# A sparse-attention block on eight cores: another order of work in the first projection stage

### Which function is being tuned?

```python
x = x + sparse_attention(layernorm(x))      # 32 heads of 8, 8 key heads; the stage that is changed
x = x + ffn(layernorm(x))                   # weights cut to three values
x = x + attention_b(layernorm(x))           # 16 heads, 4 key heads, linear bias
x = x + ffn(layernorm(x))

def sparse_attention(x):                    # 1024 positions, 256 channels, for each core
    q, k, v = split(x @ w_qkv)
    kb, vb = blocks_of_16(k) + k_pos, blocks_of_16(v) + v_pos
    ck = relu(kb @ k_cw1 + k_cb1) @ k_cw2 + k_cb2      # compressed keys
    cv = relu(vb @ v_cw1 + v_cb1) @ v_cw2 + v_cb2      # compressed values
    ck, cv = concat(mem_ck, ck), concat(mem_cv, cv)
    csim = where(cmask, q @ ck.T * SCALE, NEG)
    c_out = softmax(csim) @ cv
    sel_vals, sel_idx = top_k(softmax(mean_over_group(csim)), 8)
    rq, rk = rope(q), rope(k)
    f_out = softmax(rq @ gathered(rk, sel_idx + own).T) @ gathered(v)
    s_out = softmax(windowed(rq @ rk.T)) @ v           # windows of 64
    gates = sigmoid(x @ w_gate + b_gate)
    return (gates[..., 0] * c_out + gates[..., 1] * f_out + gates[..., 2] * s_out) @ w_out
```

### Which lines change?

In `project_a` the compression of keys and values moves ahead of the query groups: its copies, its transposes and first products run before query group 1, and its last products before group 3. GpSimd finishes the parts of one query group before it begins the next, and ScalarE's casts are in another order to go with it. The fourth group is cut after the compressed keys and values, and its write is issued after the loads of unit 0; the block's end waits for the landing of no query write but the first two (SyncE waits for the other two before it loads unit 4, in `attention_a`). The gates' exponential comes right after the gate projection, the addition of 1 goes to GpSimd, and the reciprocal of 768 columns at the block's end becomes one of 96 columns for each unit, behind the last fine maximum of the unit in `attention_a`. The parts of groups 2 and 3 lie in a tile that later holds weights. The renamed steps of the `Steps` lists and the plain changes of context are left out below.

```diff
@@ -214,7 +215,7 @@
...
-        split = m.sb("p1_split", [P, 4, 6, GRP], BF16)
+        split = m.sb("p1_split", [P, 2, 6, GRP], BF16)
@@ -335,7 +339,7 @@
...
-                                 split[:, i]).then_inc(A["s_qd"][f], 16)
+                                 parts(i)).then_inc(A["s_qd"][f], 16)
@@ -348,15 +352,13 @@
...
-                write_queries(3)
...
+                write_queries(3)
...
-                for f in range(2):
-                    sp.wait_ge(A["s_qd"][f], 32)
@@ -395,11 +397,9 @@
...
-                for i in range(2):
...
-                    te.wait_ge(act.sem, act.at(0, f"vk{i}1"))
-                    te.wait_ge(dve.sem, dve.at(0, f"g{i}1"))
-                    queries(i)
+                te.wait_ge(act.sem, act.at(0, "vk01"))
+                te.wait_ge(dve.sem, dve.at(0, "g01"))
+                queries(0)
@@ -408,15 +408,16 @@
...
-                queries(2)
+                te.wait_ge(act.sem, act.at(0, "vk11"))
+                te.wait_ge(dve.sem, dve.at(0, "g11"))
+                queries(1)
...
-                te.wait_ge(dve.sem, dve.at(0, "s1"))
-                queries(3)
+                te.wait_ge(dve.sem, dve.at(0, "ks1"))
+                queries(2)
@@ -424,6 +425,9 @@
...
+                te.wait_ge(dve.sem, dve.at(0, "s1"))
+                queries(3)
@@ -440,42 +444,54 @@
...
+                sc.wait_ge(dve.sem, dve.at(0, "g11"))
+                g = GT[:].rearrange("p u t c -> p (u t c)")
+                nc.scalar.activation(g, g, ACT.Exp, scale=-1.0).then_inc(s_gate, 1)
...
-                def plain(i):
+                def plain_high(i):
...
-                    nc.scalar.copy(split[:, i, 0, :], bank(Q_BANK[i])).then_inc(act.sem, 1)
+                    nc.scalar.copy(parts(i)[:, 0, :], bank(Q_BANK[i])).then_inc(act.sem, 1)
...
+                def plain_middle(i):
...
-                    nc.scalar.copy(split[:, i, 1, :], qres[:, i % 2, :]).then_inc(act.sem, 1)
...
-                def roped(i):
+                    nc.scalar.copy(parts(i)[:, 1, :], qres[:, i % 2, :]).then_inc(act.sem, 1)
...
+                def roped_high(i):
...
-                    nc.scalar.copy(split[:, i, 3, :], tcos[:, i % 2, :]).then_inc(act.sem, 1)
+                    nc.scalar.copy(parts(i)[:, 3, :], tcos[:, i % 2, :]).then_inc(act.sem, 1)
...
+                def roped_middle(i):
...
-                    nc.scalar.copy(split[:, i, 4, :], rres[:, i % 2, :]).then_inc(act.sem, 1)
+                    nc.scalar.copy(parts(i)[:, 4, :], rres[:, i % 2, :]).then_inc(act.sem, 1)
...
-                plain(0)
+                plain_high(0)
...
-                plain(1)
-                roped(0)
-                plain(2)
-                roped(1)
+                plain_middle(0)
+                plain_high(1)
+                roped_high(0)
+                roped_middle(0)
...
-                plain(3)
-                roped(2)
...
-                sc.wait_ge(dve.sem, dve.at(0, "g11"))
-                g = GT[:].rearrange("p u t c -> p (u t c)")
-                nc.scalar.activation(g, g, ACT.Exp, scale=-1.0).then_inc(s_gate, 1)
-                roped(3)
+                plain_middle(1)
+                plain_high(2)
+                roped_high(1)
+                roped_middle(1)
+                plain_middle(2)
+                roped_high(2)
+                plain_high(3)
+                roped_middle(2)
+                plain_middle(3)
+                roped_high(3)
+                roped_middle(3)
@@ -542,33 +558,30 @@
...
-                    nc.vector.tensor_tensor(split[:, i, 2, :], qres[:, i % 2, :], split[:, i, 1, :],
+                    nc.vector.tensor_tensor(parts(i)[:, 2, :], qres[:, i % 2, :], parts(i)[:, 1, :],
...
+                ve.wait_ge(s_kvr, 16)
+                for lo in (HA, 0):
+                    nc.vector.tensor_copy(kvh[:, lo:lo + HA],
+                                          kvr[:, :, DA * lo:DA * (lo + HA)].rearrange("r t (h d) -> r h t d", d=DA)
+                                          ).then_inc(dve.sem, 1)
...
+                ve.wait_ge(s_w["comp"], 11 * 16)
+                for kind in range(2):
...
+                    ve.wait_ge(pe.sem, pe.at(0, f"ct{kind}"))
+                    nc.vector.tensor_tensor(xT[:, kind], bank(CT_BANK + kind).rearrange("p (h r) -> p h r", h=HA),
+                                            pos[:, kind].unsqueeze(2).broadcast_to([P, HA, NBLK]),
+                                            ALU.add).then_inc(dve.sem, 1)
...
-                ve.wait_ge(s_kvr, 16)
-                for lo in (HA, 0):
-                    nc.vector.tensor_copy(kvh[:, lo:lo + HA],
-                                          kvr[:, :, DA * lo:DA * (lo + HA)].rearrange("r t (h d) -> r h t d", d=DA)
-                                          ).then_inc(dve.sem, 1)
...
-                ve.wait_ge(s_w["comp"], 11 * 16)
-                for kind in range(2):
...
-                    ve.wait_ge(pe.sem, pe.at(0, f"ct{kind}"))
-                    nc.vector.tensor_tensor(xT[:, kind], bank(CT_BANK + kind).rearrange("p (h r) -> p h r", h=HA),
-                                            pos[:, kind].unsqueeze(2).broadcast_to([P, HA, NBLK]),
-                                            ALU.add).then_inc(dve.sem, 1)
...
-                rope_products(3)
-                plain_low(3)
@@ -588,11 +601,8 @@
...
-                g = GT[:].rearrange("p u t c -> p (u t c)")
-                ve.wait_ge(s_gate, 1)
-                nc.vector.tensor_scalar(g, g, 1.0, None, ALU.add).then_inc(s_gate, 1)
-                ve.wait_ge(s_gate, 2)
-                nc.vector.reciprocal(g, g).then_inc(s_gate, 1)
+                rope_products(3)
+                plain_low(3)
@@ -616,25 +626,25 @@
...
-                    nc.gpsimd.tensor_tensor(rres[:, i % 2, :], tcos[:, i % 2, :], split[:, i, 3, :],
+                    nc.gpsimd.tensor_tensor(rres[:, i % 2, :], tcos[:, i % 2, :], parts(i)[:, 3, :],
...
-                    nc.gpsimd.tensor_tensor(split[:, i, 5, :], rres[:, i % 2, :], split[:, i, 4, :],
+                    nc.gpsimd.tensor_tensor(parts(i)[:, 5, :], rres[:, i % 2, :], parts(i)[:, 4, :],
...
-                roped(0)
-                roped(1)
-                roped_parts(0)
-                roped(2)
-                roped_parts(1)
-                roped(3)
-                roped_parts(2)
-                roped_parts(3)
+                po.wait_ge(s_gate, 1)
+                g = GT[:].rearrange("p u t c -> p (u t c)")
+                nc.gpsimd.tensor_scalar(g, g, 1.0, None, ALU.add).then_inc(s_gate, 1)
+                for i in range(3):
+                    roped(i)
+                    roped_parts(i)
...
+                roped(3)
+                roped_parts(3)
@@ -837,6 +847,8 @@
...
+                    if u == UA // 2:
+                        sp.wait_ge(A["s_qd"][1], 32)
@@ -1313,6 +1325,8 @@
...
+                        ve.wait_ge(A["s_gate"], 2)
+                        nc.vector.reciprocal(GT[:, u, :], GT[:, u, :]).then_inc(A["s_gate"], 1)
@@ -1370,6 +1384,7 @@
...
+                    po.wait_ge(A["s_gate"], 3 + u)
@@ -1406,9 +1421,13 @@
...
+    late = m.sb("w_late", [P, (2 * HID + FC * D + 2 * D)])
+    of = lambda lo, n, k: late[:, lo:lo + n].rearrange("p (k c) -> p k c", k=k)
...
-        "wfc": m.sb("wfc", [P, 2, HID]), "wproj": m.sb("wproj", [P, FC, D]),
-        "w_out": m.sb("w_out", [P, 2, D]), "w_o": m.sb("w_o", [P, 2, D]), "b_o": m.sb("b_o", [P, D]),
+        "late": late[:].bitcast(BF16).rearrange("p (n s c) -> p n s c", n=2, s=6),
+        "wfc": of(0, 2 * HID, 2), "wproj": of(2 * HID, FC * D, FC),
+        "w_out": of(2 * HID + FC * D, 2 * D, 2), "w_o": m.sb("w_o", [P, 2, D]), "b_o": m.sb("b_o", [P, D]),
```

More of the change, by code:

```diff
@@ L123, in sparse_buffers @@
         "s_qd": [sems(f"a_queries_written{f}") for f in range(2)],
+        "s_gate": sems("a_gate_steps"),
         "s_cmp": sems("a_compressed_keys_written"), "s_vc": sems("a_compressed_values_written"),
@@ L255, in project_a @@
         s_kd = sems("p1_keys_written")
-        s_gate = sems("p1_gate_steps")
+        s_gate = A["s_gate"]
         s_cls = sems("p1_cleared")
@@ L260, in project_a, with parts @@
         pe = Steps(sems("p1_pe_steps"), ["T00", "T01", "T10", "T11", "TM00", "TM01", "TM10", "TM11",
-                                         "K0", "KS0", "K1", "KS1", *q_pe[0], *q_pe[1], "ct0", "ct1", *q_pe[2],
-                                         "h0", "h1", *q_pe[3], "ck", "cv"])
+                                         "K0", "KS0", "K1", "KS1", *q_pe[0], "ct0", "ct1", *q_pe[1], "h0", "h1",
+                                         *q_pe[2], "ck", "cv", *q_pe[3]])
         act = Steps(sems("p1_act_steps"), ["T00", "T01", "T10", "T11", "vk00", "vk01", "vk10", "vk11",
-                                           "kh0", "kh1", *q_act[0], "km0", "km1", *q_act[1], "rh0", "rm0",
-                                           *q_act[2], "rh1", "rm1", "relu0", "relu1", *q_act[3], "rh2", "rm2",
```

(24 more changed lines are left out.)

### What did one profiled run look like?

The page is one execution under the profiler, slowest core; times in us unless marked ns, Lnnn a source line. Parts: engine busy times, 40 slices in busy tenths (PEclk is TensorE's granted clock), DMA queues, the critical chain, the costliest instruction groups (busy, mean ns, idle before and its releaser), DMA issues. The chain is left out here.

```text
span 780.8 us, 19896 instructions; the slowest of 8 cores (771.5 to 780.8 us)
## 1 busy us (share of the span) xinstructions
PE 648.4 (83%) x6504; PEld 358.5 (46%) x6504; DVE 504.6 (65%) x1142; ACT 382.0 (49%) x715; POOL 112.7 (14%) x217
## 2 busy tenths in 40 slices
PE   2990367999999999999999998689575899998667
PEld 2540332645545454554545444368433345453156
DVE  3475699777878888787876663054555877772042
ACT  1232600455666667666666678522141166566521
POOL 3044750020201202120020202100100000000000
PEclk9885556789999999999999999899878699999979
DMA  7745351411323333332310000080004103000000
GB/s 171 161 117 140 66 87 30 74 38 32 58 53 47 65 93 56 90 57 54 46 45 5 3 4 2 22 172 10 0 14 106 50 1 89 7 2 2 1 0 28
DMA packets 29201, 40.89 MB, mean 52 GB/s; under 512 B 11136, under 2 KB 21728, under 8 KB 27520
## 3 DMA queue, kind: packets, MB, share of 16 engines
q1 hardware_dynamic: 29040, 39.59, 24.4%
q0 software_dynamic: 64, 0.03, 0.1%
HBM read 29.14 MB, written 5.77 MB: 45 GB/s over the span
## 5 line engine op out<-in xcount | busy, mean ns | idle before, releaser
L1126 ACT ACTIVATE A_probs<-A_psum 128x512 f32<-128x512 f32 x384 | 218.8, 602 | 119.8 <-PE A_psum L1029 65.3
L1208 DVE TENSOR_REDUCE A_max<-A_psum 128x1 f32<-128x512 f32 (+3 forms) x304 | 186.8, 653 | 40.0 <-PE A_psum L955 23.0
L950 PE MATMUL A_psum<-K,Q 128*128 128x512 bf16 (+3 forms) x384 | 116.7, 347 | 10.5 <-DVE A_max L1208 8.3
L2278 DVE TENSOR_REDUCE B_max<-B_psum 128x1 f32<-128x512 f32 x128 | 81.0, 685 | 22.7 <-PE B_psum L2126 21.6
L1029 PE MATMUL A_psum<-Q,K 128*128 128x512 bf16 x256 | 93.9, 386 | 2.0 <-ACT A_probs L1126 1.9
L2260 ACT ACTIVATE B_probs<-B_psum 128x512 f32<-128x512 f32 x128 | 72.0, 596 | 43.9 <-PE B_psum L2126 43.2
L1069 PE MATMUL A_psum<-A_probs,Vf 128*32 128x256 f32 x1024 | 72.7, 391 | 0.0
L950 PEld LDWEIGHTS A_psum<-K,Q 128*128 128x128 bf16 x384 | 35.1, 99 | 67.6 <-issue 53.1
L1204 DVE TENSOR_REDUCE A_max<-A_psum 128x4 f32<-128x512 f32 x64 | 41.3, 686 | 22.5 <-PE A_psum L940 22.5
L2126 PE MATMUL B_psum<-B_Kb,B_Q 128*128 128x512 bf16 (+3 forms) x128 | 46.3, 361 | 9.2 <-PEq L1776 6.3
L2126 PE MATMUL B_psum<-B_Q,B_Kb 128*128 128x512 bf16 (+3 forms) x128 | 42.6, 339 | 5.5 <-ACT B_probs L2260 4.9
(11 more groups left out here) (286 smaller groups left out, 1121.0 us busy)
## 6 DMA issues: line engine op xcount, KB each, us to landing
Q<-qd SPq DMA_DIRECT2D x48, 128.0 KB
Q<-A_biasT SPq DMA_DIRECT2D x8, 512.0 KB, 4.4
qd<-p_split SPq DMA_DIRECT2D x4, 768.0 KB, 4.5
Qc<-qd SPq DMA_DIRECT2D x48, 64.0 KB
B_Dk<-in_b_dk SPq DMA_DIRECT2D x8, 384.0 KB
K<-kd SPq DMA_DIRECT2D x48, 48.0 KB
B_Q<-qbd SPq DMA_DIRECT2D x24, 64.0 KB, 2.3
X<-in_x SPq DMA_DIRECT2D x4, 256.0 KB, 4.1
```

The source lines that it names most:

```text
L950: last = nc.tensor.matmul(o[:, g, :], Q[p][:, 0, g0 + g, P * t:P * t + P], K[p][:, 0, PAD + lo:PAD + lo + n], start=(g == 0), stop=True, s ...
L1126: nc.scalar.activation(probs[:, k % NP, :], psum[:, SCORE_BANK + k % SCORES, :], ACT.Exp, scale=SCALE_A).then_inc(s_p, 1)
L1208: op = nc.vector.reduce_max(dst, src[:, 0:ng * n].rearrange("p (g k) -> p g k", g=ng), AX)
L2278: nc.vector.reduce_max(mx[:, kh, g, qt:qt + 1], src, AX).then_inc(s_rf, 1)
```

### How long did it take before?

| | |
|---|---|
| time, median of 3 runs | 776.81 us (776.46 to 779.22) |
| profiled execution, its own time | 782.3 us |
| span of its slowest core (core 3) | 780.8 us; all cores 771.5 to 780.8 us |
| busy: PE, DVE, ACT, POOL | 648.4, 504.6, 382.0, 112.7 us |
| last DMA issue of the first block ends | 77.38 us |
| first instructions of the second block | 77.94 us |
| PE busy between 60 and 70, 70 and 80 us | 0.00, 1.44 us |

### What happened to the run time?

The kernel now needs 0.61% less time.

| | before | changed | |
|---|---|---|---|
| time, median of 6 runs each, one chip | 776.96 us | 773.38 us | ratio 0.9939, interval 0.9918 to 0.996 |
| the same two kernels on a second chip | 782.27 us (13 runs) | 775.22 us (4 runs) | ratio 0.9897, interval 0.9847 to 0.9948 |
| profiled run, its own time | 782.3 us | 773.51 us | |
| median span of the cores of its profile | 774.7 us | 768.6 us | |
| median span of cores with a mean granted clock of 0.91 or more, second chip | 774.4 us (49 cores) | 767.8 us (24 cores) | -6.6 us |

A forecast was written before the change was run, and what follows sets the result against it. The prediction took SyncE's DMA issues to set the first block's end, with TensorE idle there. From 776.8 us it took 4.5 for the block and added 1.0 for the reciprocals: 773.3 us, range 769.5 to 777.5.

The forecast's parts named there:

- the place of the last query write: End of the first block: the last query write costs 0.5 us of SyncE issue either way.
- Term 1: First block's end: some 4.5 us sooner, 3.1 us from an earlier group 1 and 1.4 us from closed gaps.
- two gaps in SyncE's issues: SyncE's queue: 0.7 us lost ahead of the third query write and 0.7 ahead of the compressed keys, 1.4 us regained.
- group 1's share: First block, GpSimd: group 1's last part ends at 53.1 instead of 56.2 us, so 3.1 us gained.
- Term 2: Attention, VectorE: reciprocals of about 0.6 us for each of 8 units, charged 1 us in all.
- The landing of the last write isn't what ends last: First block's end: the last query write is issued ahead of 6.8 us of unit 0's loads, so its landing isn't last.
- the long reciprocal: First block's end: the reciprocal, over at 70.64 us, isn't what ends last; 4.95 us over 8 units.
- The strongest way to a slower kernel: Unit 0's loads land no sooner, 4.5 us lost; reciprocals hold TensorE 0.6 us each; near 781.5 us; slower by over 0.5%: 0.07.

### Why was the prediction right, and where its sizes were off?

The prediction was 773.3 us from three terms: 4.5 us off the first block, 1.0 us lost in the attention, nothing for the rest. Measured were 773.38 us (before 776.96), a ratio of 0.9939 with an interval of 0.9918 to 0.996. Below, "cores of the higher clock" are those with a mean granted clock of TensorE of 0.91 or more, and their spans are medians; query groups are counted from 0 as the kernel cuts them. The direction and the main mechanism held. The first term was about 2 us too small and the second 1 us too large, and one step, that the place of the last query write changes nothing, was wrong. That the number came out within 0.1 us is luck: the terms as measured sum to more than the slowest core's time shows.

**The main cause.** The end of the first block is a queue of DMA issues on SyncE, 16.6 us long with gaps of 1.8 us in all, which starts when the second query write (group 1) has landed. Before, GpSimd rotated group 2 ahead of cutting group 1's parts. With the change group 1's last part is done 4.8 us sooner on cores of the higher clock (31.7 against 26.9 us after SyncE's first write of token rows), and the queue of issues starts 4.8 us sooner. Putting only GpSimd's old order back into the changed kernel, with one pair of ScalarE's casts exchanged, cost 5.4 of the 6.6 us that the whole change is worth on such cores (773.15 us against 774.4 before and 767.8 changed; the first of them on another chip, where before took 774.35). That run overstates the share of the order, since it started the queue 6.4 us later than the changed kernel does, and 1.6 later than the kernel before; what it shows is that the time follows the start of the queue.

**But the order alone isn't enough.** With the new order of GpSimd and ScalarE alone, cores took 771.75 us, 2.6 below before: SyncE, free sooner, stood 2.6 us for the compressed keys. In the changed kernel the compressed keys are ready when SyncE comes to them (a gap of 0.1 us), and the early start reaches the end of the block. The order without the early compression gave 2.6 us, the early compression (with the gates' part and the last write's new place) without GpSimd's order 1.2, and all of it 6.6: two waits of one queue, of which the later one counts. No run had the early compression without the gates' part and the new place of the last write, so its own share of the rest isn't measured.

**Term 1, the block's end, put at 4.5 us: too small.** It was summed from 3.1 us for group 1 and 1.4 us for two gaps in SyncE's issues, 0.7 us each. Group 1 gave 4.8. The stretch behind it shrank by 2.0 to 2.3 us, not 1.4. The two gaps were 1.8 us on cores of the higher clock, and 1.6 of them closed. The prediction said that the last query write costs 0.5 us of issue either way. That holds of its own issue, but not of its place: put back ahead of unit 0's loads in the changed kernel, it made the second block open 0.9 us later. SyncE was held 0.2 to 0.4 us for group 3, and the six loads of Q behind that write took 3.21 us to issue instead of 2.10 (core 6 of each). The prediction had no term for the issues of the compressed keys, which took 5.8 us instead of 4.7 and ate 1.1 us of the gain.

The size of group 1's share was worked out from the profile's slowest core, which before had a granted clock of 0.81 between 30 and 60 us, while cores 0 and 1 had 1.00 until 50 us: eight query matmuls took 4.49 us on core 3 and 3.70 on core 0 of the same profile. I read such durations as the kernel's and carried them into the estimate. That is a part of the miss and not all of it: on cores of the lower clock group 1's last part came 3.9 us sooner (33.8 against 29.95 us), still 0.8 more than the 3.1 predicted.

**Term 2, the reciprocals in the attention, put at 1.0 us: too large.** They take 746 ns each and 6.0 us in all. With the gates' part alone the time didn't move (ratio 1.0007, 0.9981 to 1.0033), an interval too wide to tell 1 us from nothing; the traces are finer. From the write of unit 1's maxima to that of unit 6's, cores of the higher clock took 228.2 us before, 228.4 with the gates' part alone, and 228.0 and 227.0 in two profiles of the changed kernel. TensorE is busy for nine tenths there and VectorE has slack, which would explain it; no run tested that reason.

**"The landing of the last write isn't what ends last": right.** With that write put back in its place and waited for, cores of the higher clock took 768.1 us; in its place but not waited for, 768.55, and the second block opened at the same time in both, 47.4 us after SyncE's first write of token rows. Neither did the long reciprocal hold the block's end: it ended at 70.64 us on core 3, SyncE's last load at 77.38.

**The strongest way to a slower kernel** (loads that land no sooner, and each reciprocal holding a bank) didn't happen in either half: the first product of unit 0's keys and queries, which waits for unit 0's loads to land, began 7.5 to 8.1 us sooner, the first bias rows were written 6.5 to 6.8 us sooner, and the stretch with the reciprocals took no longer.

**Why 773.4 all the same.** On cores of the higher clock the change is worth 6.6 us, or 0.9915; the median time of the slowest core fell by 3.6 us, and the ratio gives 4.7 with an interval from 3.1 to 6.4 us, which nearly reaches it. On a second chip the ratio was 0.9897. In the runs in which no core was of the lower clock, the kernel before took 777.79 to 779.12 us (three runs, two chips) and the changed one 770.26 to 773.6 (seven runs, two chips): 5.2 us between the medians. How much of the rest is the pairs of cores at the lower clock is not settled, as the clocks of the first chip's timed runs of before aren't on record. The two misses of the sum (about 2 us too little gain, about 1 us too much cost, worked out) point the same way and would have put the time near 770 us; the slowest core's time hid them.

### What carries over to other kernels?

When a block ends with a queue of DMA issues, find what lets the queue start and each thing that it waits for on its way, and move all of them: here one alone showed only until the next wait. An engine that serves several groups should finish the group that a write waits for before it touches the next. And before durations are carried from a profile into an estimate, look at the granted clock of that core in that stretch and at another core.

### What did the runs show of the hardware?

**A pair of cores at 0.81 of the full clock.** The windows of the kernel before from 20 to 40 us, on core 0 and on core 3; after the busy time of each engine stand the granted clock of TensorE, the DMA share and the GB/s. Core 0:

```profile
20.00:40.00 20.00, 18.86 (x58) 9.50 (x56) 11.22 (x19) 5.34 (x11) 2.06 (x3) 1.00 0.72 156
```

and core 3:

```profile
20.00:40.00 20.00, 20.00 (x56) 9.87 (x55) 9.44 (x16) 4.97 (x10) 1.80 (x3) 0.85 0.73 159
```

Core 0 keeps the upper of the two levels (2.4 GHz), core 3 falls to 0.81 of it, which is neither of them, after TensorE has been busy without a break from 15 us on. The changed kernel on the second chip shows the same 0.81 a second time on core 0, a core of the lower kind, from 145 to 185 us, where core 2 beside it has 1.00:

```profile
145.00:160.00 15.00, 13.94 (x159) 6.95 (x160) 12.70 (x46) 8.32 (x17) 2.62 (x5) 0.81 0.21 40
160.00:185.00 25.00, 24.20 (x257) 11.85 (x258) 18.07 (x34) 14.02 (x28) 2.78 (x8) 0.81 0.22 42
```

Such cores span 780.2 us against 774.4 of the others in the kernel before, and 775.15 against 767.8 in the changed one, so a pair costs 6 to 7 us, about as much as this whole change is worth.
**GpSimd and VectorE in each other's way.** GpSimd's subtraction of 128x512 took 1.16 us in the changed kernel, where VectorE read PSUM meanwhile, and 1.60 for the same subtraction of group 1 in the kernel before, where VectorE still subtracted two SBUF tiles beside it; and VectorE's subtraction of that size took 1.74 us beside GpSimd and 0.67 by itself, all on core 3. The Trainium skill, page SBUF — State Buffer, section Who interferes with whom, states that a VectorE instruction with two SBUF inputs contends with a GpSimd instruction that reads SBUF, and that the later one is held until the earlier is done. The trace agrees: on core 3 before, the VectorE subtraction began at 51.46 beside a GpSimd addition that ended at 52.65, and ended at 53.20, 0.55 us after it, about the 0.67 us that it takes by itself.
